# Third layer of a graph network: fp32 rows into TensorE, and one more column product on ScalarE in every second group

### What does this kernel compute?

```python
xs = concat([x[edge_src, :8], x[edge_dst, :8]], axis=1)
xv = concat([x[edge_src, 8:].reshape(E, 8, 3), x[edge_dst, 8:].reshape(E, 8, 3)], axis=1)
y1, y2 = _sph(edge_vec)
h = 2.0 ** 0.5 * jax.nn.relu(emb @ W1 / 10.0 ** 0.5)          # 16 factors for each edge
w = (h @ W2 / 16.0 ** 0.5).reshape(E, 7, MUL, MOUT)            # 896 weights for each edge
wa_s, wb_s, wa_g, wb_g, wc, wd, we = [w[:, i] for i in range(7)]
s_out = PW_S * (einsum('eu,euw->ew', xs, wa_s) + INV_SQRT3 * einsum('eui,ei,euw->ew', xv, y1, wb_s))
...
edge_ftr = concat([s_act, (gates[:, :, None] * v_out).reshape(E, 24)], axis=1) * norm[:, None]
return segment_sum(edge_ftr, edge_dst, num_segments=N)
```

### What does the change do?

The rows are no longer split: TensorE transposes the fp32 rows by an fp32 identity, one transpose a column instead of three, and multiplies by fp32 weights stacked over the 96 rows, two matmuls a column instead of six. The splits on ScalarE and GpSimd and their buffers go; GpSimd gathers a chunk's rows in one run. The transposes alternate between two banks. In groups of odd number ScalarE multiplies columns 2 and 3, in the others column 3 alone, and VectorE the rest; the counts in the waits follow from that.

```diff
-        wz = [sb(f"wz{q}", [P, WN], BF16) for q in range(2)]
+        wz = sb("wz", [ZW, NA + NB])
...
-        def next_split(b, c, s):
-
-            if isinstance(c, int) and (c == NCH or (c == NCH - 1 and s >= NG - 2)):
-                return None
-            v = s // 2 + 1
-            return (b, c, v) if v < NV else (1 - b, c + 1, 0)
+        def dve_products(cc, g):
+
+            return cc * (3 * NG - NG // 2) + 3 * g - g // 2
+
+        def act_products(cc, g):
+
+            return cc * (NG + NG // 2) + g + g // 2
@@ -441,7 +433,7 @@
...
-                hold(sp, sem("split2"), NV * (c - 1))
+                hold(sp, sem("transposed2"), NG * (c - 1))
@@ -570,29 +562,9 @@
                     take(zrow(b, ZW)[:, j, ZS:ZS + F], table[2], idx[:, b, j:j + 1]
                          ).then_inc(sem(f"gathered2_{b}"), 16)
 
-            def split_rest(b, c, v):
-
-                hold(pool, sem("split2"), c * NV + v)
-                hold(pool, sem("split_high"), c * NV + v + 1)
-                pool.tensor_tensor(rest, zrow(b, ZW)[:, v * V:(v + 1) * V, :].rearrange(
-                    "p j (s f) -> p (j s) f", s=3), parts[:, (b + v) % 2, :, 0, :], ALU.subtract
-                    ).then_inc(sem("split_rest"), 1)
-
-            def split_low(b, c, v):
-
-                hold(pool, sem("split_mid"), c * NV + v + 1)
-                pool.tensor_tensor(parts[:, (b + v) % 2, :, 2, :], rest, parts[:, (b + v) % 2, :, 1, :],
-                                   ALU.subtract).then_inc(sem("split2"), 1)
-
-            def step2(i, b, c, s):
-                if s < -(-JC // TAKES) and not (isinstance(c, int) and c >= NCH - 1):
-                    take_rows(i if b == 0 else i + 1, 1 - b, c + 1, TAKES * s, TAKES * (s + 1))
-                if nxt := next_split(b, c, s):
-                    (split_rest if s % 2 == 0 else split_low)(*nxt)
-            take_rows(0, 0, 0, 0, JC)
-            split_rest(0, 0, 0)
-            split_low(0, 0, 0)
-            steps(pool, step2, 0)
+            def rows2(i, b, c):
+                take_rows(i, b, c, 0, JC)
+            chunks(pool, rows2)
...
-            def split_high(b, c, v):
-
-                if v == 0:
-                    act.wait_ge(sem("ready2"), c + 1)
-                after(act, sem("transposed2"), 2 * (c * NV + v) - 2)
-
-                z = zrow(b, ZW)[:, v * V:(v + 1) * V, :].rearrange("p j (s f) -> p (j s) f", s=3)
-                copy(parts[:, (b + v) % 2, :, 0:4:3, :],
-                     z.unsqueeze(2).broadcast_to([P, 3 * V, 2, 32])).then_inc(sem("split_high"), 1)
-
-            def split_mid(b, c, v):
-
-                act.wait_ge(sem("split_rest"), c * NV + v + 1)
-                copy(parts[:, (b + v) % 2, :, 1, :], rest).then_inc(sem("split_mid"), 1)
-
             def step2(i, b, c, s):
                 at = behind(i, b, c, s, 1)
                 if at:
@@ -723,28 +680,23 @@
                     n = c * NG + s
                     act.wait_ge(sem("transposed2"), n + 1)
                     after(act, sem("column2"), G * (n - 1))
-                    copy(tz_b[:, s % 2, :, 0:2, :].rearrange("p j s e -> p j (s e)"), turned01)
-                    copy(tz_b[:, s % 2, :, 2, :], turned2).then_inc(sem("transposed_copied2"), 1)
+                    copy(tz[0:ZW, s % 2, 0:512], bank[s % 2][0:ZW, :]).then_inc(sem("transposed_copied2"), 1)
                 if at:
                     relu2(at, 2)
-                nxt = next_split(b, c, s)
-                if nxt and s % 2 == 0:
-                    split_high(*nxt)
-                elif nxt:
-                    split_mid(*nxt)
                 if at:
                     relu2(at, 3)
                     _, _, cc, g = at
                     n = cc * NG + g
-                    act.wait_ge(sem("relu2"), G * n + 4)
                     after(act, sem("summed2"), 2 * n)
-                    act.wait_ge(sem("column2"), G * n + 4)
-                    by_hidden = [t.rearrange("p a (o k) -> p a o k", k=16) for t in
-                                 (prod[:, 3].rearrange("p (a o) -> p a o", a=2), y[:, place[3], :, 0:NA])]
-                    for k in range(16):
-                        ins = act.activation(by_hidden[0][:, :, :, k], by_hidden[1][:, :, :, k], ACT.Copy,
-                                             scale=hid[:, 0, 48 + k:49 + k])
-                    ins.then_inc(sem("act_product2"), 1)
+                    for j in (2, 3) if g % 2 else (3,):
+                        act.wait_ge(sem("relu2"), G * n + j + 1)
+                        act.wait_ge(sem("column2"), G * n + j + 1)
+                        by_hidden = [t.rearrange("p a (o k) -> p a o k", k=16) for t in
+                                     (prod[:, j].rearrange("p (a o) -> p a o", a=2), y[:, place[j], :, 0:NA])]
+                        for k in range(16):
+                            ins = act.activation(by_hidden[0][:, :, :, k], by_hidden[1][:, :, :, k], ACT.Copy,
+                                                 scale=hid[:, 0, 16 * j + k:16 * j + k + 1])
+                        ins.then_inc(sem("act_product2"), 1)
...
@@ -918,14 +868,12 @@
                     columns(at, 0)
                 if behind(i, b, c, s, 0):
                     n = c * NG + s
-                    if s % 2 == 0:
-                        pe.wait_ge(sem("split2"), c * NV + s // 2 + 1)
-                    after(pe, sem("transposed_copied2"), n)
+                    if s == 0:
+                        pe.wait_ge(sem("ready2"), c + 1)
+                    after(pe, sem("transposed_copied2"), n - 1)
                     for j in range(G):
-                        for q in range(3):
-                            to = turned01[:, j, q * P:(q + 1) * P] if q < 2 else turned2[:, j]
-                            ins = pe.transpose(to, parts[:, (b + s // 2) % 2, 3 * ((s % 2) * G + j) + q].rearrange(
-                                "p k f -> p (k f)"), ident_b[:, :])
+                        ins = pe.transpose(bank[s % 2][0:ZW, j * P:(j + 1) * P],
+                                           zrow(b, ZW)[:, s * G + j, :], ident[:, :])
                     ins.then_inc(sem("transposed2"), 1)
                 if at:
                     columns(at, 1)
@@ -938,21 +886,21 @@
                     pe.wait_ge(sem("transposed_copied2"), m + 1)
                 for j in range(2 * half, 2 * half + 2):
 
-                    if j == 3:
-                        after(pe, sem("act_product2"), m)
+                    if j == 0 and g % 2 == 0:
+                        after(pe, sem("act_product2"), act_products(cc, g) - 1)
+                    elif j == 0:
+                        after(pe, sem("product2"), dve_products(cc, g))
+                    elif j == 1:
+                        after(pe, sem("product2"), dve_products(cc, g - 1) + 2)
+                    elif j == 2:
+                        after(pe, sem("product2"), dve_products(cc, g) + 1)
                     else:
-                        after(pe, sem("product2"), 3 * m + (0, -1, 1)[j])
-                    rows_ = [tz_b[:, g % 2, j, q] for q in range(3)]
-                    for r in range(2):
-                        for q in range(2):
-                            ins = pe.matmul(y[:, place[j], 1, 0:NB], rows_[1 + r],
-                                            wz[q][:, NA + r * NB:NA + (r + 1) * NB],
-                                            start=(r == 0 and q == 0), stop=(r == 1 and q == 1))
-                    ins.then_inc(sem("hidden2"), 1)
-                    for q in range(2):
-                        ins = pe.matmul(y[:, place[j], 0, 0:NA], rows_[0], wz[q][:, 0:NA],
-                                        start=(q == 0), stop=(q == 1))
-                    ins.then_inc(sem("column2"), 1)
+                        after(pe, sem("act_product2"), act_products(cc, g))
+                    turned = tz[0:ZW, g % 2, j * P:(j + 1) * P]
+                    pe.matmul(y[:, place[j], 1, 0:NB], turned, wz[:, NA:NA + NB], start=True, stop=True
+                              ).then_inc(sem("hidden2"), 1)
+                    pe.matmul(y[:, place[j], 0, 0:NA], turned, wz[:, 0:NA], start=True, stop=True
+                              ).then_inc(sem("column2"), 1)
...
-            link(dve.tensor_copy(wz[0][:, :], w_f))
-            link(tt(w_rest, w_f, wz[0][:, :], ALU.subtract))
-            link(dve.tensor_copy(wz[1][:, :], w_rest))
-            link(tt(w_rest, w_rest, wz[1][:, :], ALU.subtract))
-            link(dve.tensor_copy(wz[0][ZW:P, :], w_rest[ZW:P, :]))
-            mark(dve.memset(wz[1][ZW:P, :], 0.0), "weights2_ready")
+            link(dve.memset(wz[:, :], 0.0))
+            link(dve.tensor_copy(wz[0:32, 0:NA], w_f[0:32, 0:NA]))
+            link(dve.tensor_copy(wz[32:64, NA:], w_f[32:64, NA:NA + NB]))
+            mark(dve.tensor_copy(wz[64:ZW, NA:], w_f[64:ZW, NA + NB:]), "weights2_ready")
...
-            def sum_pair(n, b, g, q):
-
-                dve.wait_ge(sem("product2"), 3 * n + 2 + q)
```

(25 more changed lines are left out.)

### What does the profiler show before the change?

One profiled execution on the slowest core, in us unless ns is written; L12 is line 12 of the kernel. 1 busy time (PEld: TensorE's weight loads), 2 busy tenths in 40 slices (PEclk: granted clock), 3 DMA queues, 4 the chain that ended last, 5 costly groups with the idle time before them and its releaser, 6 DMA issues.

```text
span 11374.2 us, 144441 instructions
## 1 busy us (share of the span) xinstructions
PE 8394.7 (74%) x44782; PEld 4707.8 (41%) x44782; DVE 7519.7 (66%) x12934; ACT 3534.0 (31%) x11347; POOL 8100.6 (71%) x8042
## 2 busy tenths in 40 slices
PE   2279999719999922666666666662999996999993
PEld 2245555405555511333333333331555553555552
DVE  9622233137777743999999999995766662666663
ACT  0034333200000002777777777772000001100000
POOL 6777777577777767776767767665777775777776
PEclk9976566559999966999999999996999996999996
DMA  3145454211111111111111111101111110111111
GB/s 129 16 54 69 56 67 62 35 22 32 32 32 32 33 38 24 24 31 25 25 31 24 31 25 25 31 18 26 30 30 30 33 30 22 33 30 31 32 30 27
DMA packets 903857, 399.99 MB, mean 35 GB/s; under 512 B 749673, under 2 KB 874230, under 8 KB 903149
## 3 DMA queue, kind: packets, MB, share of 16 engines
q1 hardware_dynamic: 658730, 269.24, 10.9%
q0 software_dynamic: 244672, 125.53, 7.8%
HBM read 224.25 MB, written 169.99 MB: 35 GB/s over the span
## 4 chain that ended last, share of the span: by engine, by line
POOL 45%; issue 21%; DVE 16%; PE 12%; ACT 5%; DMA 1%; DVEq 1%; ACTq 0%; POOLq 0%; SPq 0%
POOL zin L482 25%; POOL ea L482 6%; PE psum L890 6%; ACT prod L745 4%; POOL fetched L482 4%; DVE prod L1496 3%; DVE att L1506 3%; DVE fetched L1506 3%; PE psum L948 3%; POOL spread L487 3%; POOL dst_rows L482 2%; POOL att L482 2%; POOL qtemp L482 2%; DVE zout L1162 2%; DVE zin L1187 1%
## 5 line engine op out<-in xcount | busy, mean ns | idle before, releaser
L482 POOL DMA_INDIRECT zin<-table,idx x5264 | 5151.4, 979 | 1645.6 <-issue 1524.3
L890 PE MATMUL psum<-zin,dst_rows 128*128 128x448 bf16 (+1 forms) x21168 | 4317.2, 360 | 244.5 <-DVE dst_rows L1282 243.7
L890 PEld LDWEIGHTS psum<-zin,dst_rows 128*128 128x128 bf16 x21168 | 2077.9, 98 | 2146.2 <-DVE dst_rows L1282 257.4
L948 PE MATMUL psum<-wz,tz 128*128 128x400 bf16 x6272 | 1474.9, 362 | 1135.2 <-DVE prod L1496 1132.9
L638 ACT ACTIVATE dst_rows<-ident,rest 128x128 f32<-128x128 f32 x1014 | 407.0, 402 | 4150.7 <-PE psum L881 4131.4
L948 PEld LDWEIGHTS psum<-wz,tz 128*128 128x128 bf16 x6272 | 595.1, 104 | 1754.2 <-DVE prod L1496 1264.3
L1293 DVE TENSOR_TENSOR hid<-psum,dst_rows 128x448 f32<-128x448 f32 (+1 forms) x1008 | 629.6, 625 | 1025.5 <-PE psum L890 1022.5
L745 ACT ACTIVATE prod<-psum,hid 128x48 f32<-128x48 f32 x6272 | 1257.2, 390 | 102.5 <-PE psum L953 82.4
L1496 DVE TENSOR_TENSOR prod<-psum,hid 128x768 f32<-128x768 f32 x1176 | 1081.6, 947 | 222.3 <-ACT hid L755 187.7
L1282 DVE TENSOR_TENSOR dst_rows<-psum,part_row 128x896 bf16<-128x896 f32 x1014 | 1095.2, 1080 | 1.6 <-PE psum L881 1.6
L605 ACT ACTIVATE tz<-psum 128x512 bf16<-128x512 bf16 (+4 forms) x1205 | 854.7, 755 | 742.3 <-PE psum L856 399.2
(11 more groups left out here) (268 smaller groups left out, 8044.0 us busy)
## 6 DMA issues: line engine op xcount, KB each, us to landing
rows<-zout SPq DMA_DIRECT2D x112, 896.0 KB
zin<-table,idx POOLq DMA_INDIRECT x5264
rows<-zout SPq DMA_DIRECT2D x28, 952.0 KB
spread<-ea SPq DMA_DIRECT2D x33, 784.0 KB
zin<-in_a SPq DMA_DIRECT2D x28, 896.0 KB
zin<-spread SPq DMA_DIRECT2D x28, 896.0 KB
dst_rows<-spread SPq DMA_DIRECT2D x28, 896.0 KB
ea<-table,src_idx POOLq DMA_INDIRECT x728
```

What stands on the lines that cost most here:

```text
L482: return pool.indirect_dma_start(out=dst, out_offset=None, in_=src, in_offset=bass.IndirectOffsetOnAxis(ap=index, axis=0))
L890: ins = pe.matmul(picked_p[odd][:, 0:n], hot_rows[odd][:, way, :], thirds(k)[third][:, way, :], start=(way == 0 and third == 0), stop=(way ...
L948: ins = pe.matmul(y[:, place[j], 1, 0:NB], rows_[1 + r], wz[q][:, NA + r * NB:NA + (r + 1) * NB], start=(r == 0 and q == 0), stop=(r == 1 ...
```

### How fast was the old version?

| what | value |
|---|---|
| time, median of 3 | 11380.73 us (11374.08 to 11383.29) |
| profiled execution: time, span | 11376.16 us, 11374.2 us |
| busy over the span | PE 74%, PEld 41%, DVE 66%, ACT 31%, POOL 71% |
| 5800 to 6200 us (third layer) | PE 261.55, PEld 146.41, DVE 374.06, ACT 294.06, POOL 276.27 us busy of 400 |
| granted clock there | 0.92 of full speed |
| PEclk in 40 slices of the span | 9976566559999966999999999996999996999996 |

### What happened to the run time?

The kernel now needs 5.3% more time.

The changed kernel takes 11,980.39 us (median of 4, 11,976.13 to 11,983.75) against 11,382.01 us for the kernel before on the same chip: 598 us slower, ratio 1.0526, 95% interval [1.0507, 1.0544]. The time lies inside the forecast range, 160 us above the 11,820 us that was forecast.

The account below looks back on a forecast made before the run. The prediction took a loop through ScalarE to bound odd groups and VectorE mostly even ones: 134 us a chunk against 118.6, times 28, is 430 us more. It predicted 11,820 us, range 11,620 to 12,060.

Parts of the forecast that it names:

- the loop that sets the pace: Third layer: VectorE's first product, TensorE's refill, ScalarE's products, next relu; about 6.7 us before, 10.5 us in changed odd groups.
- VectorE's relief: Third layer: every second group loses one VectorE product, 0.46 us a group, 180 us in all were VectorE all.
- The odd group: Third layer: 0.9 + 2.9 + 6.4 + 0.3, about 10.5 us with two ScalarE products, hiding VectorE's other work.
- The stretch in which TensorE fills the place: Wait before ScalarE's products while TensorE refills the place VectorE's first product freed: 2.9 us, against 2.3 us before.
- The even group: Third layer: loop of 7.4 us with one ScalarE product; VectorE with its other work mostly sets 8 to 11 us.
- the next group's first relu: Stands behind ScalarE's products in its program order; VectorE's first product needs it, closing the loop.
- The forecast's terms, 11,381 and 430 us: The 430 us: seven odd groups 73 us, seven even 61 us, 134 us a chunk against 118.6, times 28.
- The forecast's strongest way to a faster kernel: ScalarE's second product overlaps VectorE's other work more, TensorE keeps full clock, VectorE's relief shows: 11,230 us; chance of faster 0.10.

### Why was the prediction right, and where its sizes were off?

**The main cause.** ScalarE's second product of an odd group, sixteen activations and 3.2 us, lies in the loop that sets the pace. With fifteen of its sixteen activations left out and nothing else altered, the kernel took 11,375.38 us, as fast as before; with them, 11,980.39 us. The prediction named this loop and forecast slower; that holds.

The mean length of a group in the third layer of each profiled execution, from the start of VectorE's first product to the start of the next group's, over all groups of a kind:

| kernel | even group | odd group |
|---|---|---|
| before | 8.47 us | 8.37 us |
| changed | 9.51 us | 10.61 us |
| changed, ScalarE with one product in every group | 8.81 us | 8.65 us |
| before, ScalarE with a second product in odd groups | 8.53 us | 10.35 us |
| changed, small matmuls in TensorE's pause | 8.53 us | 10.60 us |
| changed, the next relu between ScalarE's two products | 10.02 us | 10.15 us |
| changed, one activation in the second product | 8.67 us | 8.23 us |

The 2.24 us that an odd group gained make 439 us over 196 of them, the 1.04 us of an even group 204 us: about the 639 us by which the layer grew.

**What VectorE gives up is not what the kernel gains.** The forecast priced VectorE's relief at 180 us if VectorE were all. In the layer its busy time fell by 162 us, from 3080 to 2919 us, and its other time grew from 217 to 1018 us. VectorE was the busiest engine, 93% of the layer, but from 5000 to 7200 us, some 260 groups, it already waited 85 times for ScalarE's relu, 129.4 us in all: in groups with little other VectorE work a loop through TensorE and ScalarE was the longer one. With the second product no odd group took less than 9.82 us, where the shortest had taken 6.68 us.

**The odd group came out right in part by luck.** Forecast about 10.5 us, VectorE's other work hidden behind the loop; the mean was 10.61 us. But three of the seven odd groups of a chunk took 9.87 us, so the loop itself was priced 0.6 us too long, and the other four took 10.2 to 11.9 us. The longest followed a pause of 4.44 us in TensorE and ran at a granted clock of 0.53, which the forecast did not have. The activations were sized rightly (6.26 us for 32). The stretch in which TensorE fills the place was forecast at 2.9 us and took 2.5 us (6011.45 to 6013.96): a column was forecast at 1.6 us from a record taken at a mean clock near 0.6, and measured 1.32 us (columns started 1.31 to 1.32 us apart, 6005.55, 6006.87, 6008.18 us) against 1.01 us for the six bf16 matmuls before (6004.18 to 6005.19 us). That is 1.68 ns for each of 784 moving columns in fp32 and 0.43 ns for each of 2368 in bf16, 3.9 times as long. The Trainium skill, "FP8 and Floating Point Precision", section "TensorE Precision Notes", has true fp32 as four passes through the array; by that, and the bf16 figure of the trace, an estimate for the 784 columns is 1.34 us, and the trace agrees. The Trainium skill, "ScalarE: Activation LUTs", section "What ACT_TABLE_LOAD costs", says that a fixed cost for each activation stands beside 0.833 ns an element; by that an estimate for the 48 elements alone is 40 ns, and an activation took 0.20 us here (3.21 us over sixteen), so most of it is fixed cost, as the page has it.

**The even group was the term that was too small.** Forecast 8 to 11 us with a mean of 8.7, VectorE's own work; the mean was 9.51 us. Over 196 groups that is 157 us, nearly the whole 160 us by which the forecast fell short. The forecast let TensorE run at one clock throughout. In the trace it pauses 2.82 us for ScalarE in the odd group. Behind the pause its 400-column fp32 matmul takes 1.54 to 1.70 us instead of 0.83 us, and the granted clock is 0.51 (6017 to 6021 us), the lower of its two levels, 1.2 instead of 2.4 GHz; over the layer it fell from 0.93 to 0.81. The Trainium skill, "TensorE: Matmul & The Clock Gate", section "Part 1: The HAM clock gate", has the same two levels and ties the lower to idle time; the trace agrees. In the odd group this hides behind ScalarE's second product, but the even group's column 2 comes late, and VectorE idled 1.36 us before its third product. With seven small matmuls put into the pause the clock from 5000 to 7200 us was 0.94 instead of 0.81, the even group took 8.53 us, and the kernel took 11,804.3 us, 176 us less. With the fp32 rows alone the kernel took 11,488.27 us, 113 us more than the one before, and with the second product alone 11,743.25 us, 368 us more; the whole change cost 117 us more than these two together. By the table these lie in the even groups: they gained 1.04 us, against 0.34 us and 0.06 us in the two halves. That fits slow fp32 columns behind the pause, as the clock was 0.92 and 0.86 in the halves, but how much of the 117 us is the clock was not measured apart.

**The relu was only one of two places where the loop closes.** The forecast had the loop close through the next group's first relu, which stands behind ScalarE's products. With that relu moved between the two products the kernel took 12,015.2 us, no less. VectorE's next sum needs the second product too, and idled 1.32 us for it. Shortening the second product helped; moving the relu did not.

**The sum.** The forecast's terms, 11,381 and 430 us, give 11,811 us, and not the 11,820 us stated; the 9 us have no term.

**The other side.** The forecast's strongest way to a faster kernel, 11,230 us, had ScalarE's second product overlap with VectorE's other work. Odd groups of 9.82 us and more leave no room for it. Even the run in which that product was nearly gone took 11,375.38 us, since the fp32 rows eat the relief: they cost 113 us, and the relief was worth 113 us (11,488.27 to 11,375.38 us).

**What stays open.** How the 113 us of the fp32 rows divide between the longer columns (1.32 against 1.01 us), the vanished splits, and GpSimd's gathering of a chunk's rows in one run was not measured. The layer also began 35 us earlier in the changed kernel's trace (4415.8 against 4451.1 us); in the other traces it began anywhere from 4425.7 to 4461.1 us, so nothing is read from that.

### What carries over to other kernels?

Before moving work from the busiest engine to one with free time, walk the loop from one instruction of the busy engine to the same one a round later, through every engine that it waits for, and put the moved work in: 3.2 us moved to an engine that was 74% busy cost more than the 0.95 us that it spared the engine that was 93% busy. Ask too whether a new pause lets TensorE fall to its lower clock, since the bill then comes in the stretch behind the pause. When a loop is suspected, shorten the suspected instruction and leave all else in place; moving one of its waits may only show the next.

### What did the runs show of the hardware that was not expected?

- Seven matmuls a pair of groups, whose results nobody uses, made the changed kernel 176 us faster. Behind TensorE's 2.82 us pause the next 400-column fp32 matmul had taken 1.70 us instead of 0.94. The clock did not always fall at once: with the relu moved between the products, the first matmul behind a pause of 2.82 us took 0.94 us and those behind it up to 1.54 us.
- An fp32 column of two matmuls (784 columns in all, over 96 rows) took 1.32 us, only 1.3 times the 1.01 us of the six bf16 matmuls of the split rows (2368 columns), though each column took 3.9 times as long: the weights stacked over 96 rows made two matmuls do what six did.
